# Modulation rows by DMA, a first norm beside the other pair's MLP, and a causal mask laid by ScalarE: a two-layer transformer on Trainium2

## The chip, the cores and the metric

One core of one Trainium2 chip runs the whole program. The metric is device time in microseconds of one execution, as the median of several runs. Of one execution there is also a profile by the hardware profiler: its span runs from the first to the last instruction.

## The reference

Sixteen sequences of 128 tokens and 144 channels go through two conditioned transformer blocks. Each block computes, with 16 heads of 9 channels:

```python
mod = silu(c) @ Wa + ba                      # one row per sequence: 6 x 144 values
sh_a, sc_a, g_a, sh_m, sc_m, g_m = split(mod, 6)
x = x + g_a * attention(layernorm(x) * (1 + sc_a) + sh_a)
x = x + g_m * mlp(layernorm(x) * (1 + sc_m) + sh_m)      # 144 -> 576 -> 144
```

The first block's attention is causal (scores above the diagonal are -inf before the softmax) and its MLP uses silu; the second block's attention is full and its MLP uses gelu. All data is float32.

## The kernel before, in words

The work is cut into 16 turns. A turn takes one pair of sequences (256 tokens) through one layer. There are four streams, and turn t belongs to stream t % 4; each stream owns two PSUM banks, `ps[s]`, and its own set of SBUF tiles, and a stream's turns follow each other. In the kernel before, a stream takes its first pair through layer 0 and layer 1 (turns 0 to 3, then 4 to 7) and then its second pair (turns 8 to 11, then 12 to 15): `layer = n % 2` with n = t // 4. The four streams overlap in time.

For each engine a program is a set of generators: one for the start and one for each turn, with a `yield` after each step. The string in `ORDER` for that engine (L58) says in which order the steps of the turns stand in the engine's queue: each character is a turn, `x` is the start. An engine executes its queue strictly in that order, so a step that waits holds back all steps behind it. SP's queue has no such string before: it sends all loads at the start, and then waits for each finished pair and stores it (L238 to L265).

A turn in the kernel before goes like this. **Modulation**: `mod_f` holds silu(c) @ Wa + ba (TensorE L628, ScalarE L356), and VectorE adds 1 to the scale part and splits it in two float16 parts, `mod_b` (L469 to L473). For each half of a turn, TensorE multiplies a 0/1 selection row by `mod_b` (L657), so that all 128 partitions of each bank hold that sequence's shift, scale and gate; ScalarE copies the gate to SBUF (L392). **Norm**: VectorE takes statistics of x (L515, L519), GpSimd the root of the variance (L296, L298), VectorE applies scale (L525) and shift (L533) straight from PSUM, rounds to float16 (the hi part, L539) and forms the low part (L541); GpSimd adds the part for the edge rows (L303, L305). **Attention**: TensorE transposes h (L666 to L668; ScalarE L397 and VectorE L547 copy it out), makes q, k, v (L682), transposes q and k (L691), and in four units makes scores: in layer 0 two matmuls of an identity with a causal matrix lay the mask into the two banks (L705), eight score matmuls add to it (L710), and VectorE takes the maximum over keys (L579). After two units VectorE writes the negated maximum beside q (L584). TensorE transposes again (L719) and makes the scores transposed with the maximum subtracted (L734); ScalarE takes the exponential (L422); in layer 0 GpSimd sets the entries above the diagonal to zero (L326). TensorE multiplies by v (L747), and transposes and projects (L755 to L772). VectorE multiplies by the gate (L554), GpSimd adds to x (L309). Then come modulation and norm again for the **MLP** (L790, L443, L801, L554, L309).

`x_ok`, `gated_ok`, `norm_ok` and the other names with `_ok`, `_ps`, `_sb` are semaphores: `at(n, per_turn, k)` is the count that stream's semaphore has after step k of its n-th turn. Before, statistics of a new turn wait for the residual of the stream's turn before (L511), and modulation waits until that turn's gate product has freed the banks (L655). `gated` writes its product into `ln`, the norm's own tile.

Of the kernel before, what the change touches and what calls it, by code (L numbers as in the profile page):

```python
# [5 lines left out]
F32 = mybir.dt.float32  # L6
# [7 lines left out]
H = 16  # L14
# [35 lines left out]
MREP = 64  # L50
# [8 lines left out]
    "POOL": ("x0011021233000021301011011104422122513452320332533326637647447555488599686697776a9a979498ab8b889"  # L59
             "99b888a9adaa8dbcbc3babacdab6bb5aeebfcafeccf79ece2ed8ddffbfedecdxff"),  # L60
    "ACT": ("xxx012001xx01x12x30x000302100310021101x110113010021242111243242235223435233325233224345343163344"
            "604455744654565575442557657446565585668967667689679768977777676697a77799a9898a9b8a898899b8489b58"
            "896ba98899889aaadbaba3abdcbaadcbacbbcaadbbaacbccbxccbccbebcecfe8cfdbfecfcccdededcededefeea7fedef"
            "feddfffedeffeefddfddffdffe"),
    "DVE": ("x0xx0012011201x02010101030132131x3x12002x03020021102312112130134434x31435x4225524245224233x45434"
            "33352356565635654747746446464567656576575575478788579768699686966969189897797979772678aa8a78a8ba"
            "9baba9a90b898a959b8a898b8ba8bb39bdbdd8cadaccacaadcacbacbcccbcbdbbabdeddcceeb6dfefcfcdfeccef9ecbe"
            "feefecffffeededeeededffddfdaf7fff4defefdc8"),
    "PE": ("x021xx00x1010x010102130012010301300100200102013121110121101213002012x314231231143242213252232240"
           "354325343323423234234354234534563353456744544564454456576555464556765546576474567557865576986766"  # L70
           "76638667969578679698779677977797689697a7778798a9898a89b99a8a899b8a9988a889ba8889ba9b998b88b8a9ab"
           "daba8baacbadaab2daacbac8bbcbbacbacd4caacbbcbcacdbcbcdbecdcccbbdccefce7dcffedcefececfcecedefdef6d"
           "efddedfeefebeefeedfeddfdffedfeffcefefdfeddfadff9defffd"),
# [7 lines left out]
def first_row(turn):  # L81
    s, n = turn % STREAMS, turn // STREAMS
    return 2 * (s + STREAMS * (n // 2))
# [37 lines left out]
def two_layer_kernel(nc, x, c_rep, w_main, w_edge, w_proj, w_fc2, w_ada, edge_mask, batch_sel, out):  # L121
    ctx = ExitStack()
    with ctx:
# [17 lines left out]
        identb = sb("identb", [128, 128], BF16)  # L141
        causal = sb("causal", [128, NG, 128], BF16)
        sel = sb("sel", [MREP, B], F16)
        selc = sb("selc", [MREP, B], F32)
# [5 lines left out]
        raw_main = sb("raw_main", [MAIN, COLS], F32)  # L150
        raw_edge = sb("raw_edge", [MAIN, COLS], F32)
# [5 lines left out]
        wa_sb = [sb(f"wa_sb{l}", [HROWS, 2, MOD], F32) for l in range(2)]  # L157
        mod_f = sb("mod_f", [MREP, MOD], F32)
        mod_b = [sb(f"mod_b{l}", [MREP, MOD], F16) for l in range(2)]

        gate = each("gate", [128, 2, D], F32)
        ln = each("ln", [128, 2, D], F32)
        stats = each("stats", [128, 2, 6], F32)
# [9 lines left out]
        probs = each("probs", [128, 2, NJ, NG, 128], F32)  # L173
        rden = each("rden", [128, 2, H], F32)
# [20 lines left out]
        const_in, sel_in, c_in = sem("const_in"), sem("sel_in"), sem("c_in")  # L195
# [5 lines left out]
        sel_ok, silu_ok, fill_ok = sem("sel_ok"), sem("silu_ok"), sem("fill_ok")  # L201
# [3 lines left out]
        ada_one, ada_hi, mod_ok = sem("ada_one"), sem("ada_hi"), sem("mod_ok")  # L205

        mod_ps, gate_sb = streams(sem, "mod_ps"), streams(sem, "gate_sb")
# [4 lines left out]
        qk_hi, qk_lo, qk_dup = streams(sem, "qk_hi"), streams(sem, "qk_lo"), streams(sem, "qk_dup")  # L212
        s_ps, mx_ok, mneg_ok = streams(sem, "s_ps"), streams(sem, "mx_ok"), streams(sem, "mneg_ok")
# [4 lines left out]
        pj_ps, gated_ok, x_ok = streams(sem, "pj_ps"), streams(sem, "gated_ok"), streams(sem, "x_ok")  # L218
        f_ps, f_sb, y_ps = streams(sem, "f_ps"), streams(sem, "f_sb"), streams(sem, "y_ps")
# [5 lines left out]
        def _(sp):  # L225
            def raw(l, p):
# [8 lines left out]
            def rows(n, r0, r1):  # L235
                sp.dma_start(x_all[:, r0:r1, :], x[r0:r1, :, :].rearrange("b t d -> t b d")).then_inc(x_in[n], 16)

            sp.dma_start(c_sb[:, :, :], c_rep).then_inc(c_in, 16)  # L238
            ada(0, 0)
            sp.dma_start(selc[:, :], batch_sel).then_inc(sel_in, 16)  # L240
            sp.dma_start(edge_sb[:, :], edge_mask).then_inc(const_in, 16)
            rows(0, 0, 2)
            raw(0, 0)
            rows(1, 2, 8)
            ada(0, 1)
            ada(1, 0)
            ada(1, 1)
            raw(0, 1)
            sp.dma_start(wp_sb[0][:, :, :], w_proj[0]).then_inc(wp_in[0], 16)
# [632 lines left out]
```

## Time and profile before

| What | us |
|---|---|
| Median of 3 runs | 341.72 (341.13 to 343.35) |
| The profiled execution | 341.45 |
| Its span, first to last instruction | 339.7 |

In the profile PE is TensorE's matmul, PEld its weight load, DVE VectorE, ACT ScalarE, POOL GpSimd and SP the engine that sends the DMAs (SPq: its queue). The granted clock is TensorE's, as a share of full speed. The chain of work is followed back from the last instruction to what released each step. A group of instructions is one line of the kernel on one engine, with its count, its busy time and the mean duration of one.

### The profile page before, as it was taken

Reading aid. Unit: us, or ns where it says so; the run is one execution under the profiler, and the core shown is the slowest. Engines: PE = TensorE matmul, PEld = TensorE weight load, DVE = VectorE, ACT = ScalarE, POOL = GpSimd, SP = SyncE. Lnnn points to the kernel's source line nnn. Section 1 sums busy time; section 2 is a strip of 40 time slices with the busy share of each in tenths; the row PEclk is TensorE's granted clock in tenths of the full one; section 3 lists DMA queues with packets and bytes.
Section 4 is the critical chain, followed back from the end, with each engine's and each line's share of the span. In section 5 each row is a group of like instructions: output and inputs, shape, how many; then the busy total and the mean of one; then the engine's idle time right before and its main releaser. Section 6 shows DMA issues by size and latency. Waiting matters only on the chain.

```text
span 339.7 us, 9208 instructions
## 1 busy us (share of the span) xinstructions
PE 307.5 (91%) x3775; PEld 214.6 (63%) x3792; DVE 252.3 (74%) x642; ACT 211.2 (62%) x359; POOL 131.4 (39%) x254
## 2 busy tenths in 40 slices
PE   3798888999999998999999988998999998889995
PEld 0244356766667776777567755667667675666785
DVE  3758988879888977986767847976688789834731
ACT  2333667659768967596735784566776737867540
POOL 8121166335773224232502484406751234002322
PEclk9999779799999999999999999999999999959999
DMA  5940002000000000000000000000000000000001
GB/s 166 240 128 4 0 2 62 3 2 0 3 2 2 2 2 3 0 19 20 2 2 2 18 19 3 2 2 2 1 2 3 2 2 1 2 2 4 17 2 52
DMA packets 6817, 6.82 MB, mean 20 GB/s; under 512 B 648, under 2 KB 6072, under 8 KB 6776
## 3 DMA queue, kind: packets, MB, share of 16 engines
q1 hardware_dynamic: 6776, 6.24, 7.0%
q8 instruction: 30, 0.49, 0.6%
q14 instruction: 11, 0.09, 0.1%
HBM read 5.06 MB, written 1.18 MB: 18 GB/s over the span
## 4 chain that ended last, share of the span: by engine, by line
PE 71%; DVE 14%; ACT 6%; issue 4%; POOL 3%; DMA 1%; POOLq 0%; SPq 0%; DVEq 0%
PE ps L801 10%; PE ps L790 10%; PE ps L747 9%; PE ps L682 7%; PE ps L772 5%; DVE mx L579 5%; PE ps L710 5%; PE ps L734 4%; PE ps L657 4%; PE ps L705 4%; PE ps L628 3%; ACT probs L422 3%; PE ps L755 2%; PE ps L719 2%; PE ps L763 2%
## 5 line engine op out<-in xcount | busy, mean ns | idle before, releaser
L579 DVE TENSOR_REDUCE mx<-ps 128x8 f32<-128x1024 f32 x64 | 77.8, 1220 | 15.5 <-PE ps L710 15.1
L422 ACT ACTIVATE probs<-ps 128x1024 f32<-128x1024 f32 x64 | 65.1, 1029 | 15.6 <-PE ps L734 15.0
L309 POOL TENSOR_TENSOR x_all<-x_all,ln 128x288 f32<-128x288 f32 x32 | 25.3, 792 | 76.5 <-DVE ln L554 76.2
L326 POOL TENSOR_SCALAR_AFFINE_SELECT probs<-probs 128x1024 f32<-128x1024 f32 x32 | 35.8, 1126 | 19.5 <-ACT probs L422 19.5
L790 PE MATMUL ps<-hT,w 112*128 112x256 f16 (+1 forms) x320 | 42.3, 274 | 0.6 <-DVE hT L547 0.4
L801 PE MATMUL ps<-w_sb,probs 128*128 128x144 f32 x256 | 38.1, 291 | 0.0
L747 PE MATMUL ps<-probs,v_aug 128*20 128x128 f32 x1024 | 34.8, 287 | 0.9 <-ACT probs L422 0.5
L303 POOL TENSOR_TENSOR h_cat<-ln,h_cat 128x64 f16<-128x64 f32 x32 | 15.7, 490 | 50.5 <-DVE h_cat L539 50.5
L790 PEld LDWEIGHTS ps<-hT,w 112*128 112x128 f16 (+1 forms) x320 | 29.0, 99 | 8.9 <-issue 2.9
L801 PEld LDWEIGHTS ps<-w_sb,probs 128*128 128x128 f32 x256 | 33.3, 189 | 2.0 <-issue 1.0
L747 PEld LDWEIGHTS ps<-probs,v_aug 128*20 128x20 f32 x1024 | 27.7, 105 | 6.6 <-issue 2.2
L682 PE MATMUL ps<-w,hT 112*128 112x432 f16 (+1 forms) x128 | 30.7, 388 | 1.2 <-ACT hT L397 0.8
L734 PE MATMUL ps<-qkT 28*128 28x128 f16 x512 | 25.8, 220 | 5.0 <-ACT probs L422 3.1
L710 PEld LDWEIGHTS ps<-qkT 27*128 27x128 f16 x512 | 14.9, 94 | 19.8 <-issue 15.6
L710 PE MATMUL ps<-qkT 27*128 27x128 f16 x512 | 25.9, 220 | 1.5 <-DVE mx L579 0.8
L554 DVE TENSOR_TENSOR ln<-ps,gate 128x288 f32<-128x288 f32 x32 | 14.4, 454 | 17.2 <-PE ps L801 10.9
L397 ACT COPY hT<-ps 112x384 f16<-112x384 f16 x32 | 15.3, 480 | 18.7 <-PE ps L668 17.9
L428 ACT COPY qkT<-ps 128x256 f32<-128x256 f32 x32 | 11.9, 373 | 23.2 <-PE ps L747 23.1
L734 PEld LDWEIGHTS ps<-qkT 28*128 28x128 f16 x512 | 14.7, 93 | 17.1 <-ACT probs L422 7.8
L443 ACT ACTIVATE probs<-ps 128x512 f32<-128x512 f32 x32 | 18.8, 597 | 8.4 <-PE ps L790 8.2
L298 POOL TENSOR_TENSOR rstd<-veps,minus_half 128x2 f32<-128x2 f32 x32 | 22.4, 701 | 2.5
L657 PE MATMUL ps<-mod_b,sel 64*128 64x432 f16 x64 | 17.7, 365 | 4.7 <-DVE ln L554 2.5
(81 smaller groups left out, 595.4 us busy)
## 6 DMA issues: line engine op xcount, KB each, us to landing
out_dram<-x_all SPq DMA_DIRECT2D x8, 144.0 KB, 1.9
wa_sb<-w_ada_dram SPq DMA_DIRECT2D x4, 270.0 KB, 7.0
w_sb<-w_fc_dram SPq DMA_DIRECT2D x2, 360.0 KB, 8.8
x_all<-x_dram SPq DMA_DIRECT2D x1, 576.0 KB, 10.2
raw_main<-w_main_dram SPq DMA_DIRECT2D x2, 252.0 KB, 5.2
raw_edge<-w_edge_dram SPq DMA_DIRECT2D x2, 252.0 KB, 5.7
x_all<-x_dram SPq DMA_DIRECT2D x1, 432.0 KB, 5.9
raw_main<-w_main_dram SPq DMA_DIRECT2D x2, 189.0 KB, 5.4
```

The lines of the kernel that those rows point to most:

```text
L298: nc.gpsimd.tensor_tensor(rstd[s][:, :], veps[s][:, :], minus_half[:, :], ALU.pow).then_inc(rstd_ok[s], 1)
L309: nc.gpsimd.tensor_tensor(x_all[:, r0:r0 + 2, :], x_all[:, r0:r0 + 2, :], ln[s][:, :, :], ALU.add).then_inc(x_ok[s], 1)
L326: nc.gpsimd.affine_select(out=p, in_=p, compare_op=ALU.is_ge, fill=0.0, base=0, pattern=[[0, 2 * NG], [1, 128]], channel_multiplier=-1).th ...
L422: nc.scalar.activation(probs[s][:, b, j0:j0 + 2, :, :].rearrange("p j g q -> p (j g q)"), ps[s][:, :, :].rearrange("p i k -> p (i k)"), AC ...
L579: nc.vector.tensor_reduce(mx[s][:, b, j0:j0 + 2, :].rearrange("p j g -> p (j g)"), ps[s][:, :, :].rearrange("p i (g k) -> p (i g) k", g=NG ...
L657: last = nc.tensor.matmul(ps[s][:, b, 0:3 * D], sel[:, r0 + b:r0 + b + 1].broadcast_to([MREP, 128]), mod_b[layer][:, 3 * k * D:3 * (k + 1) ...
L682: last = nc.tensor.matmul(ps[s][:, b, 0:3 * D], hT[s][0:rows, hc, b * T:(b + 1) * T], w16[layer][0:rows, wc, 0:3 * D], start=(i == 0), sto ...
L710: last = nc.tensor.matmul(ps[s][:, i, g * 128:(g + 1) * 128], qkT[s][r:r + PARTS, b, g, :], qkT[s][r:r + PARTS, b, NG + g, :], start=(laye ...
L734: last = nc.tensor.matmul(ps[s][:, i, g * 128:(g + 1) * 128], qkT[s][r:r + MROW + 1, b, NG + g, :], qkT[s][r:r + MROW + 1, b, g, :], start ...
L747: last = nc.tensor.matmul(ps[s][SLOT * j:SLOT * j + 2 * VROW, b, a * 128:(a + 1) * 128], v_aug[s][:, b, i, NJ * a + j, :], probs[s][:, b, ...
L790: last = nc.tensor.matmul(ps[s][0:n_out, k % 2, (m % 2) * TOK:(m % 2 + 1) * TOK], w16[layer][0:rows, wc, w0:w0 + n_out], hT[s][0:rows, hc, :],
L801: last = nc.tensor.matmul(ps[s][:, b, 0:D], ff_rows(s, m, 1)[0:rows, b * T:(b + 1) * T], w2_sb[layer][0:rows, m, :], start=(m == 0), stop= ...
```

## The change

1. **Rows by DMA.** `mod_f` has 16 partitions, one for each sequence, and one tile for each layer. For each half of a turn SP sends the sequence's shift and scale (288 values) and its gate (144 values) from that one partition of `mod_f` to all 128 partitions of a new tile `rows[s]`, two DMAs of each kind, one for each sequence of the pair. L525, L533 and the gate product read `rows` in SBUF. The selection matmuls, the gate copies and the float16 split of the modulation are gone. SP gets an `ORDER` string: its loads, row transfers and stores are steps like those of other engines.
2. **Layer by layer.** `layer = n // 2`: a stream takes both of its pairs through layer 0 (turns 0 to 7) and then both through layer 1 (turns 8 to 15). The gate product goes to a tile of its own, `gated_x`. So the norm at the head of a turn waits neither for the residual of the stream's turn before nor for its banks.
3. **Mask by ScalarE.** In layer 0, ahead of each of the four score units, ScalarE copies the causal matrix into both banks (128 x 1024 float32), and the score matmuls add to that. TensorE's two mask matmuls a unit are gone.
4. **Moved to GpSimd**: the hi rounding of the norm (`high`), and the negated maximum, now one instruction a turn for both sequences.
5. The ada products of layer 1 move from the start into turn 7, with their weights loaded late into tiles that are used otherwise until then. All `ORDER` strings are new.

```diff
+            def mod_row(l, r, c0, n):
+                return mod_f[l][r:r + 1, c0:c0 + n].unsqueeze(1).broadcast_to([1, 128, n])
...
+                for k in range(2):
+                    sp.wait_ge(mod_ok, 2 * layer + k + 1)
+                    wait(sp, norm_ok[s], norm(n, k - 1, NORMED) if k else norm(n - 1, 1, NORMED))
+                    for b in range(2):
+                        sp.dma_start(rows[s][:, b, 0:2 * D], mod_row(layer, r0 + b, 3 * k * D, 2 * D)).then_inc(rows_in[s], 16)
+                    yield
+                    wait(sp, gated_ok[s], at(n, 2, k))
+                    for b in range(2):
+                        sp.dma_start(rows[s][:, b, 2 * D:3 * D], mod_row(layer, r0 + b, (3 * k + 2) * D, D)).then_inc(gate_in[s], 16)
+                    yield
...
+                def high(k):
+                    pool.wait_ge(norm_ok[s], norm(n, k, NORMED))
...
+                    nc.gpsimd.tensor_copy(h_cat[s][:, :, HI_EDGE:LO_MAIN], ln[s][:, :, :]).then_inc(norm_ok[s], 1)
...
+                pool.wait_ge(mx_ok[s], at(n, HALVES, HALVES))
+                nc.gpsimd.tensor_scalar(qk_cat[s][:, :, 0:H, MROW].rearrange("p b (g j) -> p b g j", g=NG),
+                                        mx[s][:, :, :, :].rearrange("p b j g -> p b g j"),
+                                        -1.0 / MSK, None, ALU.mult).then_inc(mneg_ok[s], 1)
...
+                if layer == 0:
+                    for u in range(HALVES):
+
+                        if u == 0:
+                            act.wait_ge(turned_sb[s][1], moved(n, QK))
+                            act.wait_ge(turned_sb[s][0], moved(n, QK))
+                        else:
+                            act.wait_ge(mx_ok[s], at(n, HALVES, u))
+                        nc.scalar.copy(ps[s][:, :, :], causal[:, :, :].rearrange("p g k -> p (g k)").unsqueeze(
+                            1).broadcast_to([128, 2, 512])).then_inc(mask_ok[s], 1)
+                        yield
...
-                        wait(dve, x_ok[s], at(n, 2, 0))
-                        if layer == 0:
+                        if layer == 1:
+
+                            dve.wait_ge(x_ok[s], at(n - 1, 2, 0))
+                        else:
                             dve.wait_ge(x_in[2 if n else min(s, 1)], 16)
...
                         nc.vector.scalar_tensor_tensor(out=ln[s][:, b, :], in0=x_all[:, r0 + b, :],
-                                                       scalar=mv[s][:, b, 0:1], in1=ps[s][:, b, D:2 * D],
+                                                       scalar=mv[s][:, b, 0:1], in1=rows[s][:, b, D:2 * D],
                                                        op0=ALU.subtract, op1=ALU.mult).then_inc(norm_ok[s], 1)
...
-                    nc.vector.tensor_tensor(ln[s][:, :, :], ps[s][:, :, 0:D], gate[s][:, :, :],
+                    nc.vector.tensor_tensor(gated_x[s][:, :, :], ps[s][:, :, 0:D], rows[s][:, :, 2 * D:3 * D],
                                             ALU.mult).then_inc(gated_ok[s], 1)
...
                     if layer == 0:
-                        for i in range(2):
-                            nc.tensor.matmul(ps[s][:, i, :], identb[:, :], causal[:, :, :], start=True, stop=False,
-                                             skip_group_check=True)
+                        pe.wait_ge(mask_ok[s], at(n, HALVES, u + 1))
```

The head of SP's string is `xx0x12x02xx10xx33x321x410x55...`: the first two `x` send c, the first ada weights, the edge mask, x of sequences 0 and 1 and the first weights; then stand turn 0's rows, x of sequences 2 to 7, the rows of turns 1 and 2, the second ada weights, gates of turns 0 and 2, and the rest of the loads among further rows.

## Rows read from the trace of the kernel before

**Rows 1.** Busy time of each engine; shares of the chain by engine and line.
```profile
PE 307.5 (91%) x3775; PEld 214.6 (63%) x3792; DVE 252.3 (74%) x642; ACT 211.2 (62%) x359; POOL 131.4 (39%) x254
...
PE 71%; DVE 14%; ACT 6%; issue 4%; POOL 3%; DMA 1%; POOLq 0%; SPq 0%; DVEq 0%
by line: PE ps L801 10.0%; PE ps L790 9.9%; PE ps L747 9.1%; PE ps L682 7.2%; PE ps L772 5.0%; DVE mx L579 4.9%; PE ps L710 4.8%; issue 4.0%; PE ps L734 3.7%; PE ps L657 3.7%; PE ps L705 3.6%; PE ps L628 3.2%; ACT probs L422 3.1%; PE ps L75
```

**Rows 2.** Busy time by stretch: length, then each engine, granted clock, DMA share, GB/s.
```profile
0.00:10.00 10.00, 3.20 (x5) 0.84 (x6) 4.39 (x22) 3.50 (x7) 7.00 (x32) 1.00 0.67 172
60.00:100.00 40.00, 38.59 (x503) 26.77 (x508) 35.01 (x83) 27.95 (x45) 22.40 (x33) 0.96 0.01 2
100.00:170.00 70.00, 66.97 (x894) 50.36 (x895) 57.65 (x154) 52.99 (x91) 23.44 (x52) 1.00 0.02 6
170.00:255.00 85.00, 79.11 (x1048) 55.89 (x1056) 62.91 (x159) 53.20 (x90) 38.98 (x64) 1.00 0.02 5
```

**Rows 3.** Groups by line and shape: what the change takes from an engine.
```profile
L657 PE MATMUL ps<-mod_b,sel 64*128 64x432 f16 x64 | 17.7, 365 | 4.7 <-DVE ln L554 2.5 <-DVE mod_b L473 1.9
L705 PE MATMUL ps<-causal,identb 128*128 128x512 bf16 x47 | 15.9, 391 | 5.1 <-DVE mx L579 2.2 <-DVE qkT L573 1.2 <-issue 1.1
L392 ACT COPY gate<-ps 128x288 f32<-128x288 f32 x32 | 12.7, 399 | 8.8 <-PE ps L657 8.5
L539 DVE CAST h_cat<-ln 128x288 f16<-128x288 f32 x32 | 11.8, 370 | 1.1
L584 DVE TENSOR_SCALAR qk_cat<-mx 128x16 f16<-128x16 f32 x32 | 7.3, 228 | 1.1
```

**Rows 4.** The chain in order of time: start, length, a mask pair on TensorE.
```profile
172.45 0.54 PE ps L705 x2
```

**Rows 5.** Groups by line and shape: the nearest to what the change adds.
```profile
L412 ACT COPY qkT<-ps 128x1024 f16<-128x1024 f16 x16 | 16.2, 1018 | 3.7 <-PE ps L691 3.6
L422 ACT ACTIVATE probs<-ps 128x1024 f32<-128x1024 f32 x64 | 65.1, 1029 | 15.6 <-PE ps L734 15.0
L317 POOL COPY qk_cat<-qk_cat 128x288 f16<-128x288 f16 x16 | 8.9, 554 | 19.8 <-ACT qk_cat L408 19.8
L309 POOL TENSOR_TENSOR x_all<-x_all,ln 128x288 f32<-128x288 f32 x32 | 25.3, 792 | 76.5 <-DVE ln L554 76.2
L296 POOL TENSOR_TENSOR veps<-mv,eps_sb 128x2 f32<-128x2 f32 x32 | 6.8, 213 | 36.2 <-DVE mv L519 36.1
```

**Rows 6.** Instructions in order of time, the start: start, length, engine, line.
```profile
4.68 0.43 SPq L236 DMA_DIRECT2D x_all<-x_dram  x1
...
8.04 0.51 ACT L356 COPY mod_f<-ps 64x432 f32<-64x432 f32 x1 [4.79 <-PE ps L628]
8.59 0.23 DVE L469 TENSOR_SCALAR mod_f<-mod_f 64x144 f32<-64x144 f32 x1 [2.02 <-ACT mod_f L356]
...
12.18 3.14 PE L628 MATMUL ps<-wa_sb,sc_sb 73*64 73x432 f32 x4
...
19.45 3.14 PE L628 MATMUL ps<-wa_sb,sc_sb 73*64 73x432 f32 x4
...
27.45 1.67 PE L628 MATMUL ps<-wa_sb,sc_sb 73*64 73x432 f32 x4
```

**Rows 7.** Instructions in order of time: VectorE's norm steps.
```profile
59.55 0.63 DVE L525 SCALAR_TENSOR_TENSOR ln<-x_all,mv,ps 128x144 f32<-128x144 f32 x2
60.77 1.17 DVE L539 CAST h_cat<-ln 128x288 f16<-128x288 f32 x1
73.31 0.31 DVE L539 CAST h_cat<-ln 128x288 f16<-128x288 f32 x1
```

**Rows 8.** Instructions in order of time: GpSimd's selects beside them.
```profile
59.64 2.13 POOL L326 TENSOR_SCALAR_AFFINE_SELECT probs<-probs 128x1024 f32<-128x1024 f32 x2
```

**Rows 9.** DMA issues: out<-in, queue, count, KB each, us from issue to landing.
```profile
out_dram<-x_all SPq DMA_DIRECT2D x8, 144.0 KB, 1.9
wa_sb<-w_ada_dram SPq DMA_DIRECT2D x4, 270.0 KB, 7.0
```

More of the change, by code:

```diff
@@ L156, in two_layer_kernel @@
         w2_sb = [sb(f"w2_sb{l}", [128, FCH, D], F32) for l in range(2)]
[L157 to L161, printed above, removed]
+        mod_f = [sb(f"mod_f{l}", [MREP, MOD], F32) for l in range(2)]
+        rows = each("rows", [128, 2, 3 * D], F32)
         ln = each("ln", [128, 2, D], F32)
+        gated_x = each("gated_x", [128, 2, D], F32)
         stats = each("stats", [128, 2, 6], F32)
@@ L282, in startup @@
                     nc.gpsimd.memset(v_aug[s][:, :, :, :, :], 0.0).then_inc(fill_ok, 1)
-                pool.wait_ge(fill_ok, 2 * STREAMS)
-                for s in range(STREAMS):
+                    if s == 0:
+                        nc.gpsimd.memset(causal[:, :, :], 0.0).then_inc(zeroed, 1)
+                        pool.wait_ge(zeroed, 4)
+                        nc.gpsimd.affine_select(out=causal[:, :, :], in_=causal[:, :, :], compare_op=ALU.is_ge,
+                                                fill=-1e30, base=0, pattern=[[0, NG], [-1, 128]],
+                                                channel_multiplier=1).then_inc(ident_ok, 1)
+                    pool.wait_ge(fill_ok, 5 * s + 2)
                     for i in range(2):
@@ L342, in _, with ada @@
         def _(act):
+            def ada(l, p):
+                act.wait_ge(ada_ps, 2 * l + p + 1)
+                cols = slice(p * MOD // 2, (p + 1) * MOD // 2)
+                nc.scalar.copy(mod_f[l][:, cols], ps[STREAMS - 1][0:MREP, p, 0:MOD // 2]).then_inc(ada_sb, 1)
             def startup():
@@ L386, in turn @@
                 s, n = t % STREAMS, t // STREAMS
-                layer = n % 2
-                def gates(k):
-                    act.wait_ge(mod_ps[s], at(n, 2, k + 1))
-                    wait(act, gated_ok[s], at(n, 2, k))
-                    nc.scalar.copy(gate[s][:, :, :], ps[s][:, :, 2 * D:3 * D]).then_inc(gate_sb[s], 1)
+                layer = n // 2
                 def h_rows(what):
@@ L397, in h_rows @@
                     nc.scalar.copy(hT[s][:, :, 0:T], src).then_inc(turned_sb[s][0], 1)
-                gates(0)
-                yield
+                if t == 2 * STREAMS - 1:
+                    for p in range(2):
+                        ada(1, p)
+                    yield
                 h_rows(H_ATT)
@@ L453, in _, with ada @@
         def _(dve):
+            def ada(l, p):
+                k = 2 * l + p
+                cols = slice(p * MOD // 2, (p + 1) * MOD // 2)
+                f = mod_f[l][:, cols]
+                dve.wait_ge(ada_sb, k + 1)
+                nc.vector.tensor_scalar(f[:, D:2 * D], f[:, D:2 * D], 1.0, None, ALU.add).then_inc(mod_ok, 1)
             def startup():
@@ L504, in turn @@
                 s, n = t % STREAMS, t // STREAMS
[L505 removed]
+                layer, r0 = n // 2, first_row(t)
                 def stats_of(k):
@@ L510, in stats_of @@
                     else:
-                        wait(dve, x_ok[s], at(n, 2, 0))
-                        if layer == 0:
+                        if layer == 1:
+                            dve.wait_ge(x_ok[s], at(n - 1, 2, 0))
+                        else:
                             dve.wait_ge(x_in[2 if n else min(s, 1)], 16)
+                    wait(dve, norm_ok[s], norm(n, k, 0))
                     for b in range(2):
@@ L562, in turn @@
                 yield
+                low(0)
+                yield
+                if t == 2 * STREAMS - 1:
+                    for p in range(2):
+                        ada(1, p)
+                    yield
                 h_rows(H_ATT)
@@ L610, in turn @@
                 yield
+                low(1)
+                yield
                 h_rows(H_MLP)
@@ L672, in turn @@
                 terms = ((0, 0, MAIN), (0, 1, MAIN), (1, 0, MAIN), (2, 2, 3 * EDGE))
-                modulation(0)
-                yield
+                if t == 2 * STREAMS - 1:
+                    pe.wait_ge(gated_ok[s], at(n, 2, 0))
+                    for p in range(2):
+                        ada(1, p)
+                    yield
                 turn_h(0)
```

264 lines of the change are left out of this document (121 added, 143 removed).

## The prediction

> **What bounds the kernel now.** I read the page's first part and the chain first. TensorE is busy 307.5 of 339.7 us, VectorE 252.3, ScalarE 211.2, GpSimd 131.4, and the chain that ended last lies on PE for 71% of the span [rows 1]. Busy PE is not PE at its peak, so the chain matters more than the share; both name PE. The table by stretches then shows where PE is not full: 3.20 of the first 10 us, but then 38.59 of 40 (60:100), 66.97 of 70 (100:170) and 79.11 of 85 (170:255) [rows 2]. So from 60 us on the kernel runs at the speed of PE's queue, and work taken off PE there is worth nearly its length. The reader is to see also how near a second engine can come beside a full PE: VectorE 35.01 of 40 (88%) in 60:100, ScalarE at most 52.99 of 70 (76%) in 100:170 [rows 2].
>
> **What leaves PE.** The modulation matmuls (L657): 64 records, 17.7 us busy. The causal matmuls (L705): 32 pairs, of whose 64 matmuls 47 are recorded, at 391 ns each, overlapping [rows 3]. A pair is bounded by two such records end to end (0.78 us) and by its mean share of the chain (3.6% is 12.2 us, 0.38 a pair) [rows 1]; whole pairs on the chain took 0.54 [rows 4], which I take: 17.3 us. Together 35.0 us of PE. The chain's own share of the two lines, 3.7% and 3.6%, is 24.8 us [rows 1]; that is the lower bound, since what the chain spends elsewhere need not move. I take 35.0, because PE stands at 93 to 96% from 60 to 255 us and because the first norm of a stream's next turn no longer waits for that stream's residual nor for its PSUM banks: in layer-by-layer order the next turn holds the other pair, and its rows lie in SBUF. That shortens a stream's wait and helps to fill the gaps that are left; I give it no term of its own.
>
> The second layer's ada products (L628, two of four) leave the start and come back in turn 7. The third product (four records) takes 3.14 us at 19.45, the fourth 1.67 at 27.45 [rows 6]. The second layer's two cost 3.14 + 1.67 = 4.8 us now and 2 x 1.67 = 3.3 then: -1.5 us.
>
> **What ScalarE takes on.** It loses 32 gate copies (L392, 12.7 us) and gains 32 mask copies of 128x1024 into PSUM. The trace has no ScalarE write to PSUM. The nearest rows are the 1024-element copy from PSUM (1018 ns) and the exponential over the same shape (1029 ns) [rows 3, 5]; I take 1.02, 32.6 us. ScalarE comes to 231.1 us, but all masks lie in layer 0, now the first eight turns: (211.2 - 12.7)/16 = 12.4 a turn, plus 4 x 1.02 = 16.5 in a layer-0 turn. PE after is (307.5 - 35.0)/16 = 17.0 a turn (each still with its part of the one-off work). So in the first half two engines are nearly equal. A mask also stands in line: its turn's scores on PE and maximum on VectorE wait for it, and behind a mask that waits for a late maximum ScalarE holds the exponentials of other streams. PE at its 93% needs 17.0/0.93 = 18.3 us a turn; ScalarE would have to be 90% busy. If ScalarE reaches VectorE's best, 88%, a layer-0 turn takes 18.75: 8 x 0.45 = +3.6 us. If it reaches only its own best here, 76%, it takes 21.7: +27 us. I take 85%, 19.4 us, nearer the first because VectorE's row is for an engine that the order feeds as densely as ScalarE will be fed: +8.8 us.
>
> **GpSimd and VectorE.** The hi cast (L539, 32, 11.8 us) and the negated maximum (L584, 32, 7.3 us) go from VectorE to GpSimd [rows 3]. There a 128x288 copy takes 0.554 us (f16) and an add over 128x288 0.792 [rows 5]; at 0.6 the casts are 19 us, the 16 merged maxima some 5 (a 128x2 operation took 213 ns, the copy 554), GpSimd 155 of 312: hidden by 50% of idle time. VectorE falls to 233 us, 14.6 a turn, under PE's 17.0.
>
> One thing goes the other way. The casts that read and write SBUF alone stretch when GpSimd is at work: 0.31 us at 73.31, but 1.17 at 60.77, where it ends 0.17 us after GpSimd's two selects (59.64 to 61.77); the norm's own step (L525) at 59.55, one operand in PSUM, took 0.63 for two across the start of the same selects [rows 7, 8]. The change moves that operand to SBUF for 128 steps (L525, L533). In the mean the casts lost 0.06 us (370 ns against 0.31) [rows 3, 7]: 128 x 0.06 = 7.7 us of VectorE, which PE's longer turn hides; I put 0.5 us on the path for norms that come late. If each met a select, 64 steps x 0.86 us (1.17 - 0.31) x GpSimd's 46% in 170:255 [rows 2] is 25 us in layer 0, VectorE reaches 14.6 + 25/8 = 17.7 a turn there, 0.7 over PE, and it costs 8 x 0.7 = 5.6 us. The Trainium skill ("SBUF — State Buffer", Who interferes with whom) says that a VectorE instruction with two SBUF inputs and a GpSimd instruction that reads SBUF exclude each other for the whole instruction. By that rule the dearer end of this range would hold and the time be some 5 us later, 319. The stretched cast (1.17 for 0.31) agrees with such a lock; that two SBUF inputs are enough for it no row here shows.
>
> **SP and the start.** Per half-turn SP sends two transfers of 144 KB and two of 72 KB: 128 in all, 0.43 us of issue each (55 us) [rows 6], 13,824 KB in total. At 1.9 us for 144 KB (the output's row) [rows 9] they need 32 x 5.7 = 182 us of queue, under the 300 us around them, and each is sent several us ahead of its reader: 0. At the start SP stands at turn 0's rows until mod_f is ready (8.04 + 0.51 + 0.23 = 8.8), and the x of streams 1 to 3, sent at 4.68 now, goes out near 10, 5 us later [rows 6]. Against that, PE's queue at the start holds ada products of 3.14 us (12.18, 19.45) ahead of the first and second stream's transposes now [rows 6], of which the second goes. I take 0, bounds -3 and +4.
>
> **Sum.** 339.7 - 35.0 - 1.5 + 8.8 + 0.5 = 312.5 us of span. The profiled execution took 341.45 us, 1.75 more than its span, and 0.27 less than the median shown, 341.72: 314.25, so 314.
>
> **The rivals.**
> *All of it comes through.* The masks hide (+0), the start gains 3: 339.7 - 35.0 - 1.5 - 3 = 300.2, with 1.75 about 302. For it: VectorE at 88% beside PE. Against: a mask copy is nearly twice the pair that it replaces. 0.14.
> *The mask takes the place of what PE gave up.* ScalarE at 76% in layer 0: 314 + 27 - 8.8 = 332. For it: that share is its best in the table now. Against: it is that low beside a PE that has no time to give, and the order of its work is laid anew. 0.13.
> *The row transfers set the pace, and it is slower.* Every transfer reads one partition 128 times, and they go through one queue in order. 13,824 KB in about 300 us is 46 KB/us, 3.1 us for 144 KB: above that VectorE waits for rows in every norm. At the output's 76 KB/us there is room; at the ada weights' 270 KB in 7.0 us (38.6 KB/us, among other loads) [rows 9] the queue alone takes 358 us, with 9 us ahead of it and some 10 behind 377, about 379 timed. Against it: the output's row, and that the low rate is from a crowded stretch. 0.14. The Trainium skill ("SBUF — State Buffer", Door 1: the DMA port swizzle) gives 27.6 GB/s for a transfer that touches only partitions 0..3, one port; were that so for reads of one partition, 144 KB would take an estimated 5.3 us and the kernel over 510. No row here has such a read.
> *The forecast*, 305 to 325 for itself (24.8 for 35.0 at the upper end; +3.6 for +8.8 and 3 us less at the start at the lower): 0.59.
>
> **How the numbers follow.** The likeliest case gives 314. The range 301 to 338 holds the forecast, the full gain and the ScalarE case, and leaves out the transfers and a little at either end, under 0.2. About 1% (338.3 to 345.1) is what a measurement of this kernel can tell from no change: faster 0.83, the first three cases less what reaches past 338; same 0.03; slower 0.14, the transfers.
>
> **What would show it.** Right: no PE record for modulation or mask; PE busy 265 to 275; ScalarE some 231; the mask copies 1.0 us each; ScalarE at 85% and PE near 88% in the first half, PE at 93% in the second; row transfers landing in 2 to 3 us and no wait of the norm steps for them. Wrong: VectorE waiting for DMA in the norms (the transfers), ScalarE under 80% with PE waiting for masks (the second rival), norm steps of 0.5 us and more with VectorE above PE (the shared access), first qkv products later than 20 us (the start).

## The result and the profile after

The changed kernel takes 564.47 us (median of 4 runs, 562.75 to 566.82), the kernel before beside it on the same chip 341.49: ratio 1.653, 95% interval 1.645 to 1.661. Slower by 223 us, where 27 us less were forecast. (Medians here are over all runs, while ratios leave disturbed runs out; so the two can differ a little.)

The page after, engine busy time, granted clock in 40 slices, DMA queue, chain; beside [rows 1]:

```profile
PE 336.7 (60%) x3664; PEld 247.0 (44%) x3664; DVE 227.8 (40%) x569; ACT 234.4 (42%) x361; POOL 150.0 (27%) x302
...
PEclk9999555668657787987875765976677895696588
...
q1 hardware_dynamic: 25128, 20.37, 59.7%
...
SPq 41%; PE 21%; DMA 21%; DVE 6%; issue 5%; ACT 4%; POOL 2%; POOLq 0%; DVEq 0%; ACTq 0%
SPq L291 19%; DMA rows<-mod_f 19%; SPq L287 15%; PE ps L791 3%; PE ps L816 3%; PE ps L843 3%; PE ps L725 2%; SPq L234 2%; PE ps L778 2%; SPq L239 2%; ACT probs L480 2%; SPq L242 1%; PE ps L832 1%; PE ps L754 1%; PE ps L807 1%
```

The chain lies on SP's queue and on the row transfers now; before, 71% of it lay on PE. No engine is above 60%. TensorE has lost some 35 us of work (the prediction's estimate) and is yet busy 29 us longer than before: it is idle for 40% of the span (before 9%), the granted clock is 0.748 in the mean (before 0.974), and products of the same shape take longer (the second MLP product 332 ns for 291). From 60 to 100 us the clock is 0.50, the lower level of 1.2 GHz.

Busy time by stretch after, columns as in [rows 2]:

```profile
60.00:100.00 40.00, 12.93 (x139) 7.92 (x141) 12.80 (x19) 16.97 (x23) 7.12 (x14) 0.50 0.85 65
100.00:170.00 70.00, 53.75 (x562) 40.09 (x563) 34.14 (x85) 35.56 (x55) 27.93 (x49) 0.67 0.57 38
170.00:255.00 85.00, 61.71 (x704) 46.00 (x701) 41.16 (x104) 51.35 (x75) 32.45 (x57) 0.84 0.55 29
```

In 60:100, PE works 12.93 of 40 us (before 38.59) while the DMA engines are busy 85% of the time for 65 GB/s. In the first 10 us of the kernel before, a share of 67% went with 172 GB/s [rows 2]; the transfers here hold the DMA engines without moving much.

The waits after (engine, line <- releaser: us in all, times, longest), first all engines, then SP's own:

```profile
POOL h_cat L341 <- DVE ln L583: 162.7, 27, 26.0
DVE ln L575 <- DMA rows<-mod_f: 152.6, 18, 24.1
...
DVE gated_x L604 <- DMA rows<-mod_f: 42.0, 8, 14.0
```

```profile
SPq L109 <- DVE ln L583: 69.6, 5, 28.6
SPq L291 <- DVE gated_x L604: 65.3, 7, 20.3
```

VectorE stands 194.6 us at two of the three steps that read `rows` (152.6 + 42.0); GpSimd's wait is the same wait one step on. It feeds back: SP (L109 is the line that waits) holds the next rows until the norm has read those in the tile, and the next gate until the gate product has.

The chain in time shows what one transfer costs (start, us, what; L287 sends 144 KB, L291 72 KB, L242 and L239 loads):

```profile
8.89 0.56 SPq L287
...
9.49 0.60 SPq L287
...
10.14 2.59 SPq L242
...
12.78 5.50 SPq L287
...
18.32 0.60 SPq L287
...
18.96 4.75 SPq L287
...
23.75 5.37 SPq L287
...
29.17 4.64 SPq L239
...
33.85 5.36 SPq L291
...
40.67 2.66 SPq L291
```

A row transfer issues in 0.6 us while the queue has room. Soon it has none: SP is then held some 5.4 us at a time, most likely until an earlier 144 KB transfer is through, and the loads of x and weights (L242, L239) behind it are held as well. 147,456 bytes in 5.4 us are 27.3 GB/s; the 72 KB transfers hold it some 2.7 us. All 128, one after the other, would make 32 x (2 x 5.4 + 2 x 2.7) = 518 us of queue, in a span of 563.

That sum is an upper end, for transfers of different pairs can overlap. From 200 to 205 us SP's string leaves only rows of sequences 8 and 9 (turn 4) and 14 and 15 (turn 7) in flight, and the queue moves 47 GB/s, more than 27.3 (columns as in [rows 2]):

```profile
200.00:205.00 5.00, 3.73 (x39) 3.02 (x37) 0.00 (x0) 4.27 (x6) 0.26 (x1) 1.00 0.66 47
```

The DMA issues after (KB each, median us from issue to landing), beside [rows 9]:

```profile
rows<-mod_f SPq DMA_DIRECT2D x64, 144.0 KB, 13.7
rows<-mod_f SPq DMA_DIRECT2D x64, 72.0 KB, 8.7
out_dram<-x_all SPq DMA_DIRECT2D x8, 144.0 KB, 2.9
```

The same 144 KB, from 128 partitions, still land in 2.9 us (before 1.9). 13.7 us is 2.5 times 5.4, a queue: two to three such transfers stand one behind the other.

And the parts of the change that came as priced (groups, with shapes; beside [rows 5]):

```profile
L468 ACT CAST ps<-causal 128x1024 f32<-128x1024 bf16 x32 | 32.6, 1020 | 23.1 <-DVE qkT L629 18.5 <-DVE mx L635 4.4
L575 DVE SCALAR_TENSOR_TENSOR ln<-x_all,mv,rows 128x144 f32<-128x144 f32 x64 | 22.6, 393 | 153.1 <-DMA rows<-mod_f 152.6 <-DVE mv L568 0.2
L583 DVE SCALAR_TENSOR_TENSOR ln<-ln,rstd,rows 128x144 f32<-128x144 f32 x64 | 22.2, 387 | 1.5 <-POOL rstd L335 1.4
L341 POOL CAST h_cat<-ln 128x288 f16<-128x288 f32 x32 | 13.6, 425 | 162.7 <-DVE ln L583 162.7
```

### The profile page after: what moved, and what is told of

The parts are those of the page before. It is cut to its first block, busy times and chain, and to the rows that moved or that the text cites. A ratio compares the mean times of both kernels' runs of the same rounds, so it can differ in the third digit from the quotient of the medians.

```text
span 563.0 us, 9143 instructions
## 1 busy us (share of the span) xinstructions
PE 336.7 (60%) x3664; PEld 247.0 (44%) x3664; DVE 227.8 (40%) x569; ACT 234.4 (42%) x361; POOL 150.0 (27%) x302
## 4 chain that ended last, share of the span: by engine, by line
SPq 41%; PE 21%; DMA 21%; DVE 6%; issue 5%; ACT 4%; POOL 2%; POOLq 0%; DVEq 0%; ACTq 0%
SPq L291 19%; DMA rows<-mod_f 19%; SPq L287 15%; PE ps L791 3%; PE ps L816 3%; PE ps L843 3%; PE ps L725 2%; SPq L234 2%; PE ps L778 2%; SPq L239 2%; ACT probs L480 2%; SPq L242 1%; PE ps L832 1%; PE ps L754 1%; PE ps L807 1%
## 5 line engine op out<-in xcount | busy, mean ns | idle before, releaser
L575 DVE SCALAR_TENSOR_TENSOR ln<-x_all,mv,rows 128x144 f32<-128x144 f32 x64 | 22.6, 393 | 153.1 <-DMA rows<-mod_f 152.6
L706 PE MATMUL ps<-ident,h_cat 128*112 128x128 f16 x64 | 16.3, 270 | 77.0 <-POOL h_cat L348 44.4
L341 POOL CAST h_cat<-ln 128x288 f16<-128x288 f32 x32 | 13.6, 425 | 162.7 <-DVE ln L583 162.7
L832 PE MATMUL ps<-hT,w 112*128 112x256 f16 (+1 forms) x320 | 52.5, 319 | 1.4 <-ACT hT L438 0.7
L706 PEld LDWEIGHTS ps<-ident,h_cat 128*112 128x112 f16 x64 | 10.0, 156 | 83.5 <-issue 38.7
L352 POOL TENSOR_TENSOR x_all<-x_all,gated_x 128x288 f32<-128x288 f32 x32 | 25.9, 811 | 68.6 <-DVE gated_x L604 68.2
L604 DVE TENSOR_TENSOR gated_x<-ps,rows 128x288 f32<-128x288 f32 x32 | 14.6, 455 | 69.0 <-DMA rows<-mod_f 42.0
L843 PEld LDWEIGHTS ps<-w_sb,probs 128*128 128x128 f32 x256 | 41.2, 227 | 2.3 <-ACT probs L499 1.2
L468 ACT CAST ps<-causal 128x1024 f32<-128x1024 bf16 x32 | 32.6, 1020 | 23.1 <-DVE qkT L629 18.5
L754 PEld LDWEIGHTS ps<-qkT 27*128 27x128 f16 x512 | 17.9, 105 | 53.2 <-issue 50.2
L807 PE MATMUL ps<-ident,o_nat 128*72 128x128 f32 x64 | 14.6, 343 | 37.9 <-DVE o_nat L649 37.7
## 6 DMA issues: line engine op xcount, KB each, us to landing
rows<-mod_f SPq DMA_DIRECT2D x64, 144.0 KB, 13.7
```

The costliest lines, as they stand in the source:

```text
L468: nc.scalar.copy(ps[s][:, :, :], causal[:, :, :].rearrange("p g k -> p (g k)").unsqueeze(1).broadcast_to([128, 2, 512])).then_inc(mask_ok[ ...
L754: last = nc.tensor.matmul(ps[s][:, i, g * 128:(g + 1) * 128], qkT[s][r:r + PARTS, b, g, :], qkT[s][r:r + PARTS, b, NG + g, :], start=(laye ...
L832: last = nc.tensor.matmul(ps[s][0:n_out, k % 2, (m % 2) * TOK:(m % 2 + 1) * TOK], w16[layer][0:rows, wc, w0:w0 + n_out], hT[s][0:rows, hc, :],
L843: last = nc.tensor.matmul(ps[s][:, b, 0:D], ff_rows(s, m, 1)[0:rows, b * T:(b + 1) * T], w2_sb[layer][0:rows, m, :], start=(m == 0), stop= ...
```

## The experiments

### What a row transfer costs: number, source partition or port

The theory: one source partition is served by one port, and that port's rate sets the queue. Rivals: the number of transfers; a limit of one partition; the rest of the change, whatever the transfers do.

**Sent once.** Rows go out for a stream's first norm only, 16 of the 128 transfers. Later turns run on stale rows: their modulation is left out, and with it SP's waits for norms and gate products.

```diff
+                    if n + k:
+                        yield
+                        yield
+                        continue
                     sp.wait_ge(mod_ok, 2 * layer + k + 1)
```

> The changed kernel, but SP sends rows and gates only for a stream's first norm (16 transfers of 128); every later norm and gate uses what then lies in the tile. This leaves out the modulation proper to the later turns. Theory 'transfers' (reading one partition 128 times is slow, and all else of the change is as predicted): the time falls from 564 to 305 to 325 us. Rival 'mask and order' (ScalarE's masks, layer by layer order and the new queues are slow in themselves): it stays above 400 us.

371.92 us. Taking 112 transfers away, and the waits in SP's queue with them, gives 192 of the 223 us back; but the 305 to 325 expected was too low. The 16 that stay stand in the first stretch (8 x 5.4 + 8 x 2.7 = 65 us of queue, an estimate) with the loads behind them, and the chain still has 16% on SPq. That it is the transfers and not SP's waits, the run from HBM below shows: it keeps all 128 and all waits.

**Two halves from one port, from two ports; four quarters.** Here `mod_f` has 128 partitions, each sequence's values every 16 of them, and every transfer is cut by destination partitions. `FROM` is (0, 32) in the first kernel (e2 in the expectations), (0, 64) in the second (e3), (0, 16, 64, 80) in the third:

```diff
-MREP = B
+MREP = 128
...
+            FROM = (0, 32)
...
+                w = 128 // len(FROM)
+                for i, o in enumerate(FROM):
+                    src = mod_f[l][r + o:r + o + 1, c0:c0 + n].unsqueeze(1).broadcast_to([1, w, n])
+                    sp.dma_start(rows[s][i * w:(i + 1) * w, b, k0:k0 + n], src).then_inc(sem, 16)
```

> The changed kernel with mod_f repeated over 128 partitions and each transfer split in two: destination partitions 0 to 63 from partition r, 64 to 127 from partition r+32, which by the Trainium skill (SBUF - State Buffer, Door 1) lies on the same port. Twice the transfers, the same bytes. Theory 'port' (the rate is that of one port): no gain, 550 to 590 us. Rival 'partition' (the rate is that of one partition): the queue's time halves, 330 to 400 us. Rival 'number of transfers' (a fixed cost of each sets the pace): slower, above 700 us.

> As e2, but the second half is read from partition r+64, on another port by the same table. Theory 'port': 144 KB in about 2.7 us, some 260 us of queue in all, 330 to 390 us. Rival 'partition': the same as e2, whatever e2 is, 330 to 400 us. Rival 'number of transfers': above 700 us.

> As e3, but each transfer in four parts of 32 partitions, read from partitions r, r+16, r+64 and r+80, on four ports by the table. Theory 'port': some 130 us of queue for all rows, so the queue no longer decides: 335 to 360 us, as with rows from HBM. Rival 'number of transfers' (512 of them now, a fixed cost of each): slower than e3's 420.84 us.

One run each. From r and r + 32: 570.81 us, as the port theory had it. From r and r + 64: 420.84, above the 330 to 390 expected but 150 us below the first. The halves are alike in size, number and destination; only the second source partition differs. DMA issues of the first and of the second:

```profile
rows<-mod_f SPq DMA_DIRECT2D x128, 72.0 KB, 9.3
```

```profile
rows<-mod_f SPq DMA_DIRECT2D x128, 72.0 KB, 5.2
```

Neither the number of transfers (twice as many, the same time) nor a limit of a single partition (two partitions, the same time) explains the first. A limit that r shares with r + 32 and not with r + 64 does, and the port is such a limit. The Trainium skill ("SBUF — State Buffer", Door 1: the DMA port swizzle) has r and r + 32 on one port and r + 64 on another, and 27.6 GB/s for one; these runs and the 27.3 GB/s above agree.

Four sources on four ports should have gone further, to 335 to 360; it took 485.36. SP's instructions in that run (start, us):

```profile
9.04 5.03 SPq L250 DMA_DIRECT2D rows<-mod_f  x8
...
14.74 10.06 SPq L250 DMA_DIRECT2D rows<-mod_f  x16
```

0.63 us each, none held back: 512 x 0.63 = 322 us of issue alone. The 36 KB pieces land in 2.9 us and SP's queue has 55% of the chain. A second limit stood right behind the first, so this run can't show whether r and r + 16 lie on different ports.

**Ports in turn.** Whole transfers again, 128, but the odd sequence of each pair is read from partition r + 80, on another port.

```diff
+                r += 80 * (r % 2)
                 return mod_f[l][r:r + 1, c0:c0 + n].unsqueeze(1).broadcast_to([1, 128, n])
```

> The changed kernel with 128 whole transfers as there, but mod_f repeated over 128 partitions and the odd sequence's rows read from partition r+80, so that the two transfers of a pair go to two ports. Theory 'port, and transfers in a queue overlap': as e3, 400 to 450 us. Theory 'port, but one transfer at a time': as the change, 550 to 575 us.

440.25 us (one run), in the 400 to 450 expected: successive transfers of one queue overlap when their sources lie on different ports. With no more instructions than the changed kernel this gets most of what the split into halves gets.

**From HBM** (e4 in the expectations)**.** `mod_f` is stored to HBM once for each half of a layer, and rows are sent from there, in the same number, size and order.

```diff
-                return mod_f[l][r:r + 1, c0:c0 + n].unsqueeze(1).broadcast_to([1, 128, n])
+                return mod_d[l][r:r + 1, c0:c0 + n].broadcast_to([128, n])
...
+                    sp.dma_start(mod_d[l][:, cols], mod_f[l][:, cols]).then_inc(mod_out[k], 16)
+                sp.wait_ge(mod_out[k], 16)
```

> The changed kernel, but each half of mod_f is stored to HBM once and the rows are sent from there, in the same transfers, sizes and order on the same queue. Theories 'port' and 'partition': the output's row gave 144 KB in 1.9 us, so the queue needs some 180 us and the time is 305 to 335 us. Rivals 'number of transfers' and 'SP in order' (SP's waits in its queue hold the rows back, whatever the rate): no gain, above 500 us.

> e4 again, timed in rounds, as the measure of the change with its transfers made cheap. 338 to 343 us, no difference from before, if the one look was typical. If the prediction's rest held (314) it would be below 325.

The first run took 340.80 us, at a granted clock of 0.919; four later runs of the same kernel took 348.09 (346.79 to 349.01), at 0.892 to 0.898, above the 338 to 343 expected; the ratio of the four is 1.023, interval 1.018 to 1.028. DMA issues of the first run:

```profile
rows<-mod_dram SPq DMA_DIRECT2D x64, 144.0 KB, 3.4
rows<-mod_dram SPq DMA_DIRECT2D x64, 72.0 KB, 3.2
```

The pages of the first run and of one of the four:

```profile
span 339.1 us, 9147 instructions
...
PE 285.8 (84%) x3664; PEld 212.8 (63%) x3664; DVE 230.6 (68%) x569; ACT 231.9 (68%) x361; POOL 150.8 (44%) x302
```

```profile
span 345.5 us, 9147 instructions
...
PE 292.3 (85%) x3664; PEld 216.5 (63%) x3664; DVE 230.7 (67%) x569; ACT 232.3 (67%) x361; POOL 149.9 (43%) x302
```

PE is idle 53.3 us in the one and 53.2 in the other: all 6.4 us between them are PE's busy time, for the same instructions at two clocks. So the rate of the source accounts for all of the 223 us, or for all but 7. With it gone the landing times, 3.4 and 3.2 us, are near the 2 to 3 that were forecast, and still the kernel is not 27 us faster: it is as fast as before or up to 2% slower, and which of the two goes with the clock that is granted. The rest asks why nothing is gained.

### What work on TensorE is worth

The prediction counted 35 us off PE as 35 us. Two edits of the kernel before: the mask pairs taken out, and the mask pairs issued twice. (Kernels without a mask ahead of the scores take the maximum over all keys; what lies above the diagonal is still set to zero after the exponential.)

```diff
-                    if layer == 0:
-                        for i in range(2):
-                            nc.tensor.matmul(ps[s][:, i, :], identb[:, :], causal[:, :, :], start=True, stop=False,
-                                             skip_group_check=True)
...
```

```diff
-                        for i in range(2):
+                        for i in (0, 1, 0, 1):
```

> The kernel before, with the 64 mask matmuls taken out and nothing else changed (the cut after the exponential alone makes layer 0 causal; the softmax is the same function). Theory 'PE decides' (the prediction's step: 17.3 us of TensorE's queue, worth nearly its length): 322 to 332 us, a ratio of 0.94 to 0.97. Rival 'the chain moves on' (other engines and the order take up the gap): less than 6 us, a ratio above 0.98.

> The kernel before with each pair of mask matmuls issued twice: 64 matmuls and some 17.3 us more on TensorE, nothing else touched. Taking the pairs away gave 2.4 us. By 'PE is at the balance point' the two directions differ: work added to a queue that is 91 per cent busy costs most of its length, 352 to 360, and the earlier figure was small because the other engines stood close behind. By 'TensorE's work and its clock trade against each other' the added work costs as little as the removed work gave, 341 to 346, and the granted clock rises from 0.975 toward 0.99.

Taken out: 338.28 us against 340.75, ratio 0.993 (0.989 to 0.996). Doubled: 352.31 against 340.34, ratio 1.034 (1.027 to 1.041). The same work, 17.3 us by the prediction's estimate, is worth 2.4 us in one direction and 12.0 in the other. The pages, without the mask and with it doubled:

```profile
span 335.4 us, 9097 instructions
...
PE 297.7 (89%) x3728; PEld 212.9 (63%) x3728; DVE 253.1 (75%) x642; ACT 210.9 (63%) x359; POOL 131.4 (39%) x254
```

```profile
span 349.9 us, 9336 instructions
...
PE 316.4 (90%) x3839; PEld 219.2 (63%) x3856; DVE 253.5 (72%) x642; ACT 211.2 (60%) x359; POOL 131.9 (38%) x254
```

Without the mask PE is busy only 9.8 us less than before [rows 1], not 17.3, and idle 5.5 us more (335.4 - 297.7 = 37.7 against 339.7 - 307.5 = 32.2). With it doubled PE is busy 8.9 us more, at a clock of 0.980, and idle 1.3 more (33.5). PE's waits in the two (as above), before and without the mask:

```profile
PE ps L734 <- ACT probs L422: 3.1, 7, 0.6
PE ps L657 <- DVE ln L554: 2.5, 5, 0.8
```

```profile
PE ps L730 <- ACT probs L422: 4.2, 9, 0.9
PE ps L657 <- DVE ln L554: 3.8, 7, 1.3
```

The work that went was replaced by more of the short waits for VectorE and ScalarE, and by longer products at a granted clock of 0.953 for 0.974 (the second MLP product 302 ns for 291). The reading that fits both runs: a queue at 91% was full in the sense that what is added costs, but it was not the sole bound, so what is taken away pays little.

### The mask on ScalarE, on TensorE, and nowhere; the start

Rows come from HBM in all of these. The string of SP decides what stands ahead of turn 0's rows: two loading steps as in the change, four (the string shown), or all of the first seven (`xxxxxxx0120210x33...`). The mask is by ScalarE (the change), by TensorE (the matmuls of before), or left out.

```diff
-    "SP": ("xx0x12x02xx10xx33x321x410x5565...
+    "SP": ("xxxx01202xx10xx33x321x410x5565...
...
-                        nc.scalar.copy(ps[s][:, :, :], causal[:, :, :].rearrange("p g k -> p (g k)").unsqueeze(
-                            1).broadcast_to([128, 2, 512])).then_inc(mask_ok[s], 1)
```

Seven loads first, mask by ScalarE (e6):

> e4 (rows from HBM) with SP's string changed so that the first seven loads stand ahead of turn 0's rows. Theory 'start': in its first 60 us e4 had 34.3 us of TensorE work against 48.0 before, since x and weights came late behind SP's wait; loads first give back 7 to 14 us: 327 to 334 us. Rival 'masks': the time goes elsewhere and the start is made up later: 337 to 341 us.

Seven, no mask (e7):

> e6 without any mask before the maximum: the maximum is over all keys and the cut after the exponential alone makes layer 0 causal (the softmax is the same function). ScalarE loses 32 copies, 32.6 us; TensorE's work is that of e6. Theory 'masks on ScalarE are on the path' (ScalarE stood at 84 to 91% in layer 0): 10 us or more below e6. Rival 'masks hidden': within 4 us of e6.

Seven, mask by TensorE:

> e6 with the mask put back on TensorE (two matmuls a unit, as before) and no mask on ScalarE, order otherwise as in e6. Prediction's own step (35.0 less 8.8, a mask move worth some 8 to 17 us): 8 to 17 us above e6. Rival 'the move only trades one bound for the other': within 5 us of e6.

Two, no mask:

> e4 (rows from HBM, SP's order as in the change) without any mask before the maximum. From e6 and e7 the mask on ScalarE costs some 8 to 11 us: 328 to 334 us. Rival 'masks hidden': 337 to 341 us as e4.

Four, mask by ScalarE (the 34.6 us and the 348 that it names are those of two loads first; with seven first PE has 29.9 us of the first 60):

> Rows from HBM, and SP's first four steps of the start (x of all early sequences and the second ada weights among them) ahead of turn 0's rows. With the rows behind every load, PE is busy 34.6 us of the first 60, the kernel before 48.0, and the time is 348. Theory 'start': the 13 us that PE lacks there are lost for good, and half of them or more come back here: 336 to 342. Rival 'no place': what comes back at the start is waited for later, because the order of the queues and TensorE's clock decide: 345 to 352.

Four, no mask:

> The run with four loads first, without any mask before the scores (the entries above the diagonal are still set to zero after the exponential). Against that run: by 'ScalarE in layer 0 decides' 6 to 10 us less, as in the two earlier pairs (348 to 340); by 'it only filled waits' 0 to 2 less.

Four, mask by TensorE:

> The run with four loads first, with the mask laid by TensorE's matmuls as before. TensorE gets 17.3 us of work more than in the run without a mask. By 'PE decides' it is 10 us and more above that one; by 'TensorE has waits and clock to spare' within 3 us of it, with a granted clock higher by 0.02 or more, and 3 to 8 below the mask by ScalarE.

Medians in us of 4 to 10 runs, in brackets the interval of the ratio to the kernel before, then the lowest and the highest:

| ahead of the rows | mask by ScalarE | mask by TensorE | no mask |
|---|---|---|---|
| two loads | 348.09 (1.018 to 1.028); 346.79 to 349.01, and the one run of 340.80 | not run | 340.18 (0.986 to 0.996); 335.10 to 348.34 |
| four | 346.96; 340.31 to 348.71 | 345.96 (0.996 to 1.010); 339.98 to 351.82 | 337.95 (0.982 to 0.992); 333.37 to 341.18 |
| seven | 352.64 (1.026 to 1.038); 350.83 to 353.42 | 346.77 (1.008 to 1.021); 345.50 to 348.91 | 346.45 (0.991 to 1.005); 339.54 to 349.66 |

Runs of one kernel lie up to 13 us apart here, and in the main the longer ones have the lower clock: with two loads and no mask 335.10 us at 0.936 and 348.34 at 0.892.

Across a row: with seven loads first the mask costs, by the ratios 1.032, 1.014 and 0.998, some 12 us on ScalarE and 6 us on TensorE more than none at all. Much of this goes with the clock. ScalarE's five runs all have 0.893 to 0.897, and the three runs without a mask at 0.892 to 0.897 took 349.00 to 349.66 us, 3 to 4 below ScalarE's median and not 12. With four loads first, at a clock of 0.919, it is 340.31 by ScalarE against 337.98 and 336.78 with no mask. Whether ScalarE's mask itself brings the lower clock, these runs don't show. Moving the mask to ScalarE lost 6 us with seven loads first instead of gaining (TensorE's runs have 0.931 to 0.943); with four loads first the two engines can't be told apart. In no order did ScalarE's mask beat TensorE's clearly. PE's waits with two loads first show the place:

```profile
PE ps L717 <- POOL h_cat L359: 10.3, 4, 9.0
...
PE ps L765 <- ACT ps L479: 9.3, 10, 2.4
```

L765, the scores, waits 10 times for ScalarE's mask, 9.3 us in all. The other line is the start, the first transposes waiting for the first norm.

Against what was expected: seven loads first missed both of its ranges; without a mask it came 6 us lower and with TensorE's mask also 6 us lower, which no theory had; two loads without a mask came where "masks hidden" had it; four without a mask came 9 us below ScalarE's by the medians, as "ScalarE in layer 0 decides" had it, but 2 to 4 at the same clock.

Down a column: seven loads first came out slowest; the rows now stand behind the loads (VectorE waits 11.1 us for them, 5.6 with two loads first). Four loads first tells nothing of the start, for it hardly moved it: the first q, k, v product begins at 18.05 against 18.24 with two (before: 16.48). Ahead of it the chain has mod_f, its store (1.9 us with four loads) and the row (3.1 us), one after the other. What the late start costs shows in the first three 20 us of the run with two loads first, and below it of the kernel before (columns as in [rows 2]):

```profile
0.00:20.00 20.00, 5.69 (x16) 1.88 (x17) 7.69 (x38) 3.70 (x7) 9.24 (x34) 1.00 0.54 147
20.00:40.00 20.00, 14.49 (x124) 8.75 (x122) 14.30 (x30) 14.08 (x24) 6.14 (x15) 0.83 0.63 161
40.00:60.00 20.00, 14.46 (x202) 9.13 (x202) 14.25 (x23) 18.03 (x25) 8.34 (x16) 0.58 0.26 70
```

```profile
0.00:20.00 20.00, 12.86 (x29) 4.22 (x30) 11.34 (x46) 5.52 (x14) 9.27 (x38) 1.00 0.87 217
20.00:40.00 20.00, 17.51 (x147) 8.97 (x149) 15.77 (x32) 10.55 (x20) 3.89 (x10) 0.98 0.05 12
40.00:60.00 20.00, 17.67 (x219) 10.83 (x219) 16.45 (x34) 12.46 (x22) 12.04 (x16) 0.84 0.09 27
```

PE is busy 34.6 of these 60 us against 48.0 of the kernel before, and the clock is 0.58 in the third 20 us where before had 0.84. Over the whole run PE's idle time grows by 21 us (345.5 - 292.3 = 53.2 against 32.2), and 13.4 of them lie in these 60 us. The busy time falls by 15.2 us for some 36.5 us of work removed (307.5 to 292.3), at a clock of 0.898 for 0.974; in the run at 0.919 by 21.7.

Mask by TensorE against none, four loads first: 17.3 us of PE work cost 8 us by the medians, some 6 by the ratios, at a clock of 0.940 for 0.914 in the profiled runs: between what "PE decides" and "to spare" gave, neither fits alone.

The best version is the one with four loads first, rows from HBM and no mask ahead of the scores: 337.95 us, 0.987 of before (0.982 to 0.992). But the kernel before without its mask has 338.28 (0.989 to 0.996), and the two intervals overlap: a gain from the rows by DMA and the new order is not shown.

## Why the prediction was wrong, step by step

**The row transfers: the step that failed.** "At 1.9 us for 144 KB (the output's row) [rows 9] they need 32 x 5.7 = 182 us of queue, under the 300 us around them, and each is sent several us ahead of its reader: 0." They hold up to 518: a read from one partition took 5.4 us for 144 KB, 27.3 GB/s, and with another source the 223 us are gone, or all but 7 of them. The row chosen was nearest in size, but its 128 partitions are the very thing the new transfers lack; it could say nothing of a read from one partition. The prediction said itself that no row had such a read; with prices so far apart the term was open, and 0.14 was too little for the slow end. The rival itself was right in mechanism and place, and named the sign that came: VectorE waiting for DMA in the norms. Its 379 us was bounded by a row that also had many partitions (38.6 KB/us; measured 144/5.4 = 26.7). The sentence on the Trainium skill's port rule, 5.3 us and over 510, was the one that held: 5.4 and 564. Since some transfers overlap, the queue alone does not make up the 564; SP's waits for norms and gate products that are late themselves (69.6 and 65.3 us) fit the rest, but no run takes them apart.

**"Work taken off PE there is worth nearly its length": failed too.** It was hidden under the transfers, and the mask taken out of the kernel before shows it: 2.4 us for 17.3. PE's 93 to 96% and 71% of the chain said that PE was never long without work, not that no other engine was close. PE's busy time, forecast at 265 to 275 us, is 285.8 and 292.3 with rows from HBM, at clocks of 0.919 and 0.898. The same rows had VectorE at 88% beside it, and the forecast read that as room for VectorE. The other half, the 17.7 us of the modulation, was not tried alone on the kernel before; with rows from HBM and no mask the change gains 0.9% for some 36.5 us.

**The mask on ScalarE: the price right, the place wrong.** 1020 ns for 1.02 us; ScalarE in all 234.4 us (231.9 with rows from HBM) for 231.1. But +8.8 for 17.3 less should have left a gain of 8.5; against TensorE's mask it loses 6 with seven loads first, at a lower clock, and gains nothing that shows with four.

**The start: 0 with bounds -3 and +4: too narrow.** With the rows of the change SP is held again and again from 12.78 us on, and the first q, k, v product begins at 26.09 us, past the 20 that the prediction named as the sign (before 16.48). Even with rows from HBM PE has 13.4 us less done by 60 us.

**Right:** no modulation or mask on PE; GpSimd's casts 0.425 us (0.6 taken), its total 150.0 for 155; VectorE 227.8 for 233. The norm steps with two operands in SBUF rose from 359 ns each to 393 and 387 (L575 and L583 above), 128 x 0.03 = 4 us, and to 413 and 418 in the first run from HBM, 7 us: near the 7.7 taken, not the 25 of a full lock at every select. The 319 us by the Trainium skill's sharing rule had no chance to show beside the transfers. These steps before:

```profile
L525 DVE SCALAR_TENSOR_TENSOR ln<-x_all,mv,ps 128x144 f32<-128x144 f32 x64 | 20.3, 359 | 1.3 <-ACT gate L392 0.8
L533 DVE SCALAR_TENSOR_TENSOR ln<-ln,rstd,ps 128x144 f32<-128x144 f32 x64 | 20.3, 359 | 1.7 <-POOL rstd L298 1.5
```

**Open:** how the 27 to 34 us that are missing with rows from HBM (340.80 or 348.09 for 314) divide between the late start, the lower clock and ScalarE's mask. No run here changes the start alone, or the clock.

## What to carry to other kernels

Price a DMA by its narrower side: a row broadcast from one SBUF partition to 128 ran at 27.3 GB/s here, one port's rate, however wide the destination; read it from HBM, or from copies on several ports, and count SP's issue time (0.6 us each) before cutting it into more pieces. An engine that is busy 93% of the time need not be the only bound: before a move is counted at full length, take the work out of the old kernel, and put it in twice; here that gave 2.4 and 12.0 us for the same estimated 17.3. In a queue that is served in order every load behind a slow transfer pays for it, so a new transfer at the start wants a look at what it stands in front of.

## What was not expected of the hardware

Two transfers in one queue overlap when their sources lie on different ports (440 us with r and r + 81 for a pair) and not when they lie on one (564 with r and r + 1), though each is a single-partition read. SP can be held 5.4 us at one issue, where a free queue takes 0.6. The bigger surprise is the clock: with less work, TensorE's granted clock fell from 0.974 to 0.953 with the mask removed, 0.919 to 0.892 with rows from HBM and 0.748 in the changed kernel, and products of the same shape got longer with it; with the mask doubled it was 0.980.
